# Another order of the same instructions on four engines of a two-layer gated cross-attention kernel

### What is the reference?

```python
x = x + tanh(g_xattn[0]) * L0_xattn(layernorm(x), ctx)   # 4 heads, softmax over 375 keys, output projection
x = x + tanh(g_ffn[0])   * L0_ffn(layernorm(x))          # linear plus a low-rank weight
x = x + tanh(g_xattn[1]) * L1_xattn(layernorm(x), ctx)   # 1 head of 256, softmax over 375 keys
x = x + tanh(g_ffn[1])   * L1_ffn(layernorm(x))          # 16-head self-attention + 8 experts, top 2 by a gate
```

### What does the change do?

The calls in all five `body` lists stand in another order. No step is added or taken away, none is altered inside, and all waits stay. On TensorE the point at which the loop begins is moved as well: it now begins with ffn0, so that steps of one batch carry another letter (scores0 is now called with a, norm_T(2) with c, experts(3) with e and experts(0) with d); this by itself changes nothing in the cycle of the list. The diff, cut (GpSimd and VectorE to the lines that are spoken of):

```diff
             def body(a, b, c, d, e, f, more):          # SyncE
+                if FF: store(f)
                 if A and not first(a): load_x(a)
                 if C: fetch_held(c)
                 if A: hold_context(a)
+                if B: load_x0(b)
                 if A and more: load_ctx_T(a + 1)
-                if B: load_x0(b)
                 if A: load_weights(a)
-                if FF: store(f)
                 if B: load_ctx_n(b)
...
             def body(a, b, c, d, e, f):                # TensorE, after; all lines of the list
+                if C: ffn0(c)
                 if EE: experts(3, e)
                 if B: max0_T(b)
-                if C: ffn0(c)
                 if B: scores0_T(0, b)
                 if B: scores0_T(1, b)
                 if EE: values2(e)
                 if A: project_k(a)
+                if DD: norm_T(3, d, bankD, pv2, "norm", d - 1)
+                if C: norm_T(2, c, bankC, f0_s, "x2", c)
+                if A: project_v(a)
+                if C: query_keys(c)
+                if DD: project_vg(d)
+                if A: lora_1(a)
+                if B: values0(b)
+                if C: scores1(c)
+                if DD: project_qk(d)
+                if C: max1_T(c)
+                if DD: experts(0, d)
+                if B: out0_T(b)
+                if C: scores1_T(c)
+                if DD: scores2(d, a, b)
+                if B: project_o(b)
+                if C: sums1(c)
+                if A: layer1_A(a)
+                if A: lora_2(a)
+                if A: norm_T(0, a, bankB, wo_s, "x1", a - 1)
+                if DD: experts(1, d)
+                if DD: max2_T(d)
+                if C: out1(c)
+                if A: lora_3(a)
+                if DD: scores2_T(d)
+                if A: project_q(a)
+                if B: norm_T(1, b, bankC, o1_s, "x3", b - 1)
+                if DD: experts(2, d)
+                if A: scores0(a)
...
             def body(a, b, c, d, e, f):                # ScalarE
                 if EE: exp2(0, e)
-                if A: wqo_hi(a)
+                if B: hi(qs, "ps", b, q_hi[:], ...)
+                if A: wk_hi(a)
+                if A: wv_hi(a)
                 if EE: exp2(1, e)
-                if B: hi(qs, "ps", b, q_hi[:], ...)
+                if C: xT_hi(1, c, bankC, f0_s, "ps")
                 if EE: weigh_experts(2, e)
-                if C: xT_hi(1, c, bankC, f0_s, "ps")
...
                 if B: exp0(0, b)
+                if B: exp0(1, b)
                 if B: probs0_hi(0, b)
-                if B: exp0(1, b)
                 if C: normalise(2, x2, c)
                 if B: probs0_hi(1, b)
-                if B: wf_hi(b)
+                if A: A_hi_copy(a)
+                if A: keys_hi(a)
                 if C: xT_hi(2, c, bankC, qps, "ps")
...
             def body(a, b, c, d, e, f):                # VectorE
+                if C: xT_lo(1, c, bankC, f0_s, "ps")
                 if B: max0(0, b)
-                if A: wqo_lo(a)
                 if B: max0(1, b)
-                if C: xT_lo(1, c, bankC, f0_s, "ps")
+                if C: residual(f0_s, "x2", c, x2, bankC, x1, o1_s, "x3", 2)
                 if EE: probs2_lo(1, e)
-                if C: wex_lo_half(0, c)
                 if EE: probs2_lo(0, e)
-                if C: residual(f0_s, "x2", c, x2, bankC, x1, o1_s, "x3", 2)
                 if C: stats(2, x2, f0_s, "x2", c)
                 if C: mean_var(2, c)
...
             def body(a, b, c, d, e, f):                # GpSimd
+                if A: gate_wo(a)
...
+                if A: ctxT_hi(a)
+                if EE: add_experts(0, e)
                 if C: rstd(1, c)
...
```

More of the change, by code:

```diff
@@ L608, in body @@
                 A, B, C, DD, EE, FF = (v is not None for v in (a, b, c, d, e, f))
-                if DD: norm_T(2, d, bankC, f0_s, "x2", d)
-                if EE: norm_T(3, e, bankD, pv2, "norm", e - 1)
-                if B: project_v(b)
-                if B: lora_3(b)
-                if DD: query_keys(d)
-                if EE: project_vg(e)
-                if A: lora_1(a)
-                if C: values0(c)
-                if EE: project_qk(e)
-                if A: lora_2(a)
-                if DD: scores1(d)
-                if C: out0_T(c)
-                if EE: experts(0, e)
-                if DD: max1_T(d)
-                if C: project_o(c)
-                if DD: scores1_T(d)
-                if EE: scores2(e, b, c)
-                if B: norm_T(0, b, bankB, wo_s, "x1", b - 1)
-                if DD: sums1(d)
-                if EE: experts(1, e)
-                if EE: max2_T(e)
-                if DD: out1(d)
-                if EE: scores2_T(e)
-                if B: project_q(b)
-                if EE: experts(2, e)
-                if B: layer1_A(b)
-                if B: scores0(b)
-                if C: norm_T(1, c, bankC, o1_s, "x3", c - 1)
+                if C: ffn0(c)
                 if EE: experts(3, e)
                 if B: max0_T(b)
-                if C: ffn0(c)
                 if B: scores0_T(0, b)
@@ L1114, in body @@
                 A, B, C, DD, EE, FF = (v is not None for v in (a, b, c, d, e, f))
-                if A: bias_o(a)
-                if B: mean_var(0, b)
                 if EE: xT_lo(3, e, bankD, moe[NG - 1], "ps")
@@ L1124, in body @@
                 if EE: gate_neg(e)
[L1125 removed]
+                if DD: max1(d)
+                if B: wqo_lo(b)
                 if EE: gate_max(e)
                 if EE: gate_index(e)
[L1128 to L1134 removed]
+                if A: wk_lo(a)
+                if C: norm0(c)
+                if B: values_lo(b)
+                if EE: gate_indexf(e)
+                if EE: gate_recip(e)
+                if C: out0_lo(c)
+                if EE: q2_lower(e)
+                if B: lora_add(b)
+                if C: A_lower(c)
+                if DD: wex_lo_half(2, d)
+                if EE: max2(0, e)
                 if C: residual(wo_s, "x1", c, x1, bankB, x0, f0_s, "x2", 1)
+                if EE: k2_lower(e)
                 if C: stats(1, x1, wo_s, "x1", c)
[L1137 removed]
+                if EE: max2(1, e)
                 if C: mean_var(1, c)
[L1139 removed]
+                if A: ctxT_lo(0, a)
+                if B: xT_lo(0, b, bankB, qs, "ps")
+                if A: ctxT_lo(1, a)
                 if C: wf_lo(c)
[L1141 to L1147 removed]
                 if DD: recip1(d)
```

105 lines of the change are left out of this document (44 added, 61 removed).

### What did one profiled run look like?

How to read it: one execution, slowest core, us unless ns; L and a number is a source line. 1 busy time by engine, 2 the same in 40 slices (tenths; PEclk the granted TensorE clock), 3 DMA queues, 4 the chain that set the end, 5 groups by cost and what they waited for, 6 DMA issues and landing times. The chain is left out here.

```text
span 901.3 us, 34062 instructions
## 1 busy us (share of the span) xinstructions
PE 814.7 (90%) x11440; PEld 642.2 (71%) x11440; DVE 684.3 (76%) x1519; ACT 616.6 (68%) x1360; POOL 487.0 (54%) x876
## 2 busy tenths in 40 slices
PE   3688999999999999999999999999999999998875
PEld 1567777777777777787777777777778787776654
DVE  2668778887877778888777887877888787777543
ACT  3375777776677777667777776677777667777543
POOL 6663554556555454565554556555454655554364
PEclk9779999999999999999999999999999999999998
DMA  8512222221122222211222221122222211221100
GB/s 256 198 41 72 72 80 79 77 77 50 37 67 77 77 77 77 69 35 51 76 77 77 77 77 43 39 72 77 77 77 77 58 41 54 77 61 44 40 7 11
DMA packets 40966, 63.30 MB, mean 70 GB/s; under 512 B 5293, under 2 KB 27205, under 8 KB 40677
## 3 DMA queue, kind: packets, MB, share of 16 engines
q1 hardware_dynamic: 40932, 62.87, 22.5%
HBM read 49.96 MB, written 12.89 MB: 70 GB/s over the span
## 5 line engine op out<-in xcount | busy, mean ns | idle before, releaser
L1200 POOL TENSOR_SCALAR ln_ve<-ln_mv 112x1 f32<-112x1 f32 x128 | 31.1, 243 | 309.0 <-DVE ln_mv L956 308.9
L1313 POOL TENSOR_TENSOR part<-part 112x256 f32<-112x256 f32 x224 | 172.4, 770 | 16.0 <-ACT part L818 3.3
L818 ACT ACTIVATE part<-bankE,cgS 112x256 f32<-112x256 f32 x256 | 107.4, 474 | 1.8 <-PE bankE L330 1.1
L330 PE MATMUL bankE<-wexs_hi,xT_hi 128*112 128x512 f16 x256 | 98.7, 386 | 4.4 <-ACT part L818 4.4
L330 PE MATMUL bankE<-wexs_lo,xT_hi 128*112 128x512 f16 x256 | 97.0, 379 | 0.0
L330 PE MATMUL bankE<-wexs_hi,xT_lo 128*112 128x512 f16 x256 | 97.0, 379 | 0.0
L1204 POOL TENSOR_TENSOR ln_rs<-ln_ve,cst 112x1 f32<-112x1 f32 x128 | 82.7, 646 | 10.7
L826 ACT ACTIVATE xn<-x,ln_sh,ln_rs 112x255 f32<-112x255 f32 x96 | 57.8, 602 | 41.1 <-POOL ln_sh L1207 41.1
L1207 POOL TENSOR_SCALAR ln_sh<-ln_mv,ln_rs 112x1 f32<-112x1 f32 x128 | 66.4, 519 | 22.2 <-POOL ln_rs L1204 22.2
L1050 DVE TENSOR_TENSOR p_lo<-p2T,p_hi 112x896 f16<-112x896 f32 x64 | 67.5, 1096 | 8.5 <-ACT p_hi L803 8.5
L1092 DVE TENSOR_REDUCE mx<-quad 112x8 f32<-112x896 f32 x64 | 66.8, 1086 | 1.5 <-PE quad L558 1.4
(11 more groups left out here) (230 smaller groups left out, 3243.8 us busy)
## 6 DMA issues: line engine op xcount, KB each, us to landing
ctf<-in_ctx_T SPq DMA_DIRECT2D x32, 375.0 KB, 4.0
ctn<-in_ctx_n SPq DMA_DIRECT2D x32, 375.0 KB
hold<-kvA SPq DMA_DIRECT2D x32, 281.2 KB, 3.5
kc<-hold SPq DMA_DIRECT2D x32, 187.5 KB
xin<-in_x SPq DMA_DIRECT2D x32, 112.0 KB, 5.4
x<-in_x SPq DMA_DIRECT2D x32, 112.0 KB, 3.6
out_x<-xout SPq DMA_DIRECT2D x32, 112.0 KB, 3.3
wex<-in_w_exp SPq DMA_DIRECT2D x1, 2048.0 KB, 11.1
```

The lines of the kernel that those rows point to most:

```text
L330: last = mm(o, w, m, start=(n == 0), stop=(n == len(terms) - 1))
L818: act.activation(part[:, e, :], bankE[0:LQ, n * D:(n + 1) * D], ACT.Identity, scale=cgS[:, e:e + 1])\
L1313: pool.tensor_tensor(part[:, k, :], part[:, k, :], part[:, k - 1, :] if k else x3[:], ALU.add).then_inc(moe_sum[j].sem, 1)
```

### How long did it take before?

| | us |
|---|---|
| timed runs, median (lowest to highest) of 3 | 902.57 (900.64 to 902.83) |
| the profiled execution | 903.05 |
| its span, first to last instruction | 901.3 |
| TensorE busy | 814.7 (90%) |
| VectorE busy | 684.3 (76%) |
| ScalarE busy | 616.6 (68%) |
| GpSimd busy | 487.0 (54%) |

### What happened to the run time?

Change in run time: -2.5%.

The changed kernel takes 878.89 us (median of 4, 877.57 to 880.72), the kernel before 902.01 us (median of 4, 900.64 to 902.83). The ratio is 0.9747, with a 95% interval of 0.9724 to 0.9769. Forecast were 885.5 us, in a range of 870 to 904. The span fell from 901.3 to 876.7 us, by 24.6.

The account below looks back on a forecast made before the run. TensorE, busy 90% of the span, was taken as the bound. From the profiled 903.05 us, 18.3 for iterations came off and 1.2 for the start was added: 885.9, or 885.5 as median; range 870 to 904.

Parts of the forecast that it names:

- S4: TensorE stretch scores0_T to norm_T(2): the wait for xn goes, 5.55 to 4.35 us, gain 1.20 an iteration.
- xn has 0.6 us to spare: At norm_T(2): xn ready 7.7 us after scores0, TensorE there at about 8.3, so the whole wait goes.
- S3: TensorE stretch scores0 to scores0_T: new waits for m0h and xT_lo(1), 3.33 to 3.72 us, cost 0.39 an iteration.
- S1: TensorE stretch norm_T(2) to scores2_T: scores1_T waits a little for m1h, cost 0.2 us an iteration.
- S2: TensorE stretch scores2_T to scores0: unchanged at 3.23 us, cost 0, bounds -0.1 and +0.3.
- rival D: VectorE's ctxT_lo holds up GpSimd's rstd(1) by 1.10 us, delaying xn(1) and exp2: 0.7 in S2, 906 us; chance 0.14.
- Iterations: TensorE's iteration falls from 26.04 to 25.43 us, a gain of 0.61, 30 times: 18.3 us.
- rival A: S3's handoffs better hidden and no wait in S1: iteration 25.0 us, 30 us gained, 873 us; chance 0.17.
- Start: Before the loop is full: layer1_A (3.39 us), ahead of the first norm_T(0), fills a 2.23 us wait; cost 1.2 us.
- Drain: End of the run, where chains between engines decide: 0, bounds -3 and +3 us.
- B: Rival: half the gain goes, some five places with little cover give 0.1 us each: iteration 25.9, 899 us; chance 0.15.
- C: Rival: xn stays late, later statistics and p0_lo beside ln_sh use up the 0.6 us: 902 to 904; chance 0.06.

Follow-up runs that it names:

- e1: The kernel before with one line of VectorE's list moved, stats(0) ahead of probs0_lo(0): 870.4 us, ratio 0.9640.
- e9: The changed kernel with VectorE's ctxT_lo(0) and ctxT_lo(1) moved behind stats(3): 871.4 us, ratio 0.9658.
- e5: The changed kernel with the preparation of the experts' weights (GpSimd's less_wex and matching halves) put later: 873.8 us, ratio 0.9686.
- e6: The changed kernel with one line of VectorE's list moved, mean_var(1) ahead of max2(1): 888.2 us, ratio 0.9854.
- e7: The changed kernel with both the experts' weights prepared later and mean_var(1) ahead of max2(1): 885.9 us, ratio 0.9823.
- e12: The changed kernel with both the experts' weights prepared later and ctxT_lo moved behind stats(3): 872.9 us, ratio 0.9661.
- e2: The kernel before with the changed kernel's whole VectorE list, all other lists old: 1106.7 us, ratio 1.2248.
- e4: The changed kernel with ScalarE's old list: 956.9 us, ratio 1.0587.
- e10: The changed kernel with TensorE's ffn0 put back behind experts(3) and max0_T: 948.9 us, ratio 1.0528.

### Why was the prediction right, and where it was not?

The mechanism of the main term was right and the time is within 0.8%. The closeness is partly luck: the iterations were off by 12 us and the start by 7, in opposite directions, and the end by another 3.

- **S4, right.** Forecast -1.20, measured 4.42 - 5.55 = -1.13. e1 shows the cause as put in the prediction: p0_lo held ln_sh, and without that the whole wait is gone. "xn has 0.6 us to spare" was about right: xn ended at 408.74 and TensorE came at 409.26. One step of the argument did not come: p0_lo doesn't start later because both exp0 stand ahead of p0_hi(0) (6.91 after scores0, 6.90 before). It was ln_sh that came 0.28 earlier, and it clears p0_lo by 0.17 us only, so two or three tenths elsewhere would, by these rows, have brought the hold back. That this is what parts them in the changed kernel is read from its rows; no run tests it alone.
- **S3, mis-sized.** Forecast +0.39, measured -0.05. The step that failed is the handoff max0_T to scores0_T: I added up single legs to 0.88; it takes 404.65 - 404.04 = 0.61. The first leg, max0_T to the copy, is 0.29 and not the 0.39 of max2_T. The last one, "from its end at 409.28 to scores0_T at 409.52 is 0.24", was no handoff: TensorE was still in ffn0 until then. With nothing in between it is 0.06 (the copy starts at 404.33, takes 0.26 and ends at 404.59; scores0_T starts at 404.65). ffn0 takes 0.70 and not 0.79, and its wait is 0.2 and not 0.3. The wait for m0h has come, but 0.35 in each of 32 where about 0.7 was said. What pays for it is that norm_T(1) (0.24) has left the stretch and that the block of experts ahead of max0_T takes 1.30 and not 1.59, as the maxima are now done by its end.
- **S1, mis-sized.** Forecast +0.20, measured -0.03. Scores1_T doesn't wait for m1h at all. The step that failed is the same leg of 0.24, and the three q2/k2 copies are shorter too:

```profile
416.42 0.24 ACT L703 ACTIVATE m1h<-bankC 1x112 f16<-1x112 f32 x1
...
416.81 0.21 PE L330 MATMUL bankC<-qp_hi,kc 128*125 128x112 f16 x1
```

  The copies start at 415.51, so they take 0.91 up to m1h where I had 1.06. m1h is done at 416.66, 2.62 after project_qk's start at 414.04; with a handoff of 0.06 scores1_T could start at 2.68 where I had 2.97, and TensorE gets there after its 2.77 of other work.
- **S2, missed.** Forecast 0, measured +0.19: rival D's mechanism, at a quarter of its price, because ln_ve and ln_rs were held for 0.14 and 0.44 us and not one of them for 1.10. By D's own reckoning, with 0.4 us to spare, a hold of 0.58 costs 0.18. e9 shows it, and gives 0.27 an iteration back.
- **Iterations, more than forecast.** The sum of the four is -1.02 where -0.61 was forecast, and the 28 iterations from the fourth scores0 on give 30.2 us where 30 were to give 18.3. In an iteration it is rival A that came (25.0).
- **Start, failed.** Forecast +1.2, measured +8.6 at the fourth scores0. I had looked only at layer1_A, and that term was wrong: it is hidden and costs nothing. What costs 2.6 up to the first scores0 is ScalarE's order ahead of the first xn and lora_3 ahead of project_q. That is read from the rows, not shown by a run. The largest part I had not looked at: GpSimd's less_wex, moved beside VectorE's first p0_lo, makes the two p0_lo 4.7 us longer; e5 shows it, with 4.25 of the 8.6 gone. It is the rule that I had quoted for ln_sh, the other way round: the Trainium skill, "SBUF — State Buffer", section "Who interferes with whom", gives the port for the whole instruction to whichever issues first, and here GpSimd's did, 0.41 us ahead. By that rule, the trace agrees: 6.33 us against 1.62. It goes further in one point, since p0_lo was shut out for four GpSimd instructions and not for one. The rest of the start is in part TensorE's granted clock, 0.50 from 24 to 36 us after and 0.57, 0.90 and 0.67 in the three stretches of 4 us before.
- **Drain, within its bounds.** Forecast 0, measured -3.0. At least 2.65 of it is not the new order's: from the last scores0 on, e5 runs the same instructions in the same order on every engine as the changed kernel, and takes 78.3 us where that takes 75.65. The drain of e6, e7, e9 and of the changed kernel takes 76 us, that of e5, e12, e1 and before 78 to 79; in the second 10 us of it the granted clock was 0.89 to 0.93 in the first four and 0.77 to 0.79 in the others. That the clock makes the difference is argued from these rows, not shown.

Rivals B and C fell: the handoffs were shorter than estimated, not longer.

One thing in the rows doesn't fit the rule as quoted. By the starts in the profile ln_sh (412.94) came 0.15 us ahead of p0_lo (413.09) and was held all the same; so was ln_rs (422.32, with kvA at 422.37) in the changed kernel and ln_ve (425.27, with kvA at 425.40) in e6. The start of a GpSimd instruction in the profile is thus not the moment that decides; one that started 0.41 ahead (37.98 and 38.39) did hold VectorE.

### What carries over to other kernels?

Look in the timeline for a short instruction that takes several times its usual length, and at what the neighbour engine does beside it; here one held instruction of one column on the path was the whole wait, and moving one line on the other engine took it away. Then look whether anything waits for it: the same hold on ln_rs of layer norm 0 cost nothing. Before an instruction is moved to avoid such a meeting, read the list of each engine that takes part, since its own order may leave the meeting where it was (e6). An order of one engine is only good beside the orders of the others (e2, e4, e10), and a handoff is taken from a measured start to start, not from legs added up.
